# Windowed attention over group-normalised images: the output projection's operands from fp32r to scaled fp16, the output bias moved to ScalarE, and the last VectorE operation made one instruction

**Trace summary.** The page is one execution under the profiler, slowest core; times in us unless marked ns, Lnnn a source line. Parts: engine busy times, 40 slices in busy tenths (PEclk is TensorE's granted clock), DMA queues, the critical chain, the costliest instruction groups (busy, mean ns, idle before and its releaser), DMA issues.

```text
span 3932.4 us, 134126 instructions
## 1 busy us (share of the span) xinstructions
PE 3778.8 (96%) x51712; PEld 2812.8 (72%) x51712; DVE 3103.2 (79%) x5528; ACT 2733.0 (70%) x5124; POOL 2014.2 (51%) x3207
## 2 busy tenths in 40 slices
PE   4999999999999999999999999999999999999998
PEld 3777777777777777777777777777777777777776
DVE  6887878777778878787878877887788777787876
ACT  5776767767676767677776767676767767676774
POOL 4555555545555555555545555555555545555553
PEclk9999999999999999999999999999999999999999
DMA  3554555455555554555555545554555455545544
GB/s 86 131 136 125 135 133 137 126 130 138 134 126 131 142 133 125 130 143 131 128 136 131 134 125 136 134 134 125 136 134 134 127 130 139 133 126 134 141 120 113
DMA packets 248095, 513.40 MB, mean 131 GB/s; under 512 B 58576, under 2 KB 59024, under 8 KB 247440
## 3 DMA queue, kind: packets, MB, share of 16 engines
q1 hardware_dynamic: 247440, 504.40, 50.4%
HBM read 118.31 MB, written 117.44 MB: 60 GB/s over the span
## 4 chain that ended last, share of the span: by engine, by line
PE 78%; DVE 14%; issue 7%; DVEq 0%; SPq 0%; ACT 0%; POOL 0%; DMA 0%; POOLq 0%
PE ps_out L305 21%; PE ps_q L305 13%; PE ps_k L305 13%; PE ps_v L305 11%; PE ps_s L334 10%; PE ps_o L346 9%; DVE half_var L531 6%; DVE sc L581 2%; DVE var L529 2%; DVE x_sb L564 2%; PE ps_tot L393 1%; DVE var L527 1%; DVEq L183 0%; DVE pt_f L594 0%; DVE st L523 0%
## 5 line engine op out<-in xcount | busy, mean ns | idle before, releaser
L648 POOL TENSOR_TENSOR sc<-sc,mx 128x512 f32<-128x512 f32 x512 | 536.5, 1048 | 1044.1 <-DVE mx L588 1044.1
L429 ACT ACTIVATE xn<-x_sb,norm_add,norm_mul 112x128 f32<-112x128 f32 x2048 | 1033.0, 611 | 5.8 <-POOL norm_add L641 5.8
L660 POOL TENSOR_TENSOR sc<-sc,rs 128x512 f32<-128x512 f32 x512 | 537.1, 1049 | 704.4 <-DVE rs L609 700.7
L446 ACT ACTIVATE q_sb<-ps_q 128x512 f32<-128x512 f32 x512 | 305.6, 597 | 846.0 <-PE ps_q L305 845.9
L305 PE MATMUL ps_out<-ohi,wo_s 128*112 128x256 f32 x4096 | 783.7, 293 | 50.1 <-DVE x_sb L564 50.1
L305 PEld LDWEIGHTS ps_out<-ohi,wo_s 128*112 128x112 f32 x4096 | 561.6, 175 | 160.3 <-issue 82.0
L305 PE MATMUL ps_q<-xhi,wqk 112*128 112x512 f16 x2048 | 616.1, 383 | 52.6 <-issue 42.9
L576 DVE TENSOR_TENSOR olo<-ps_o,ohi 128x512 fp32r<-128x512 f32 x512 | 344.7, 673 | 370.0 <-ACT ohi L469 302.6
L305 PE MATMUL ps_k<-xhi,wqk 112*128 112x512 f16 x2048 | 610.5, 380 | 0.0
L334 PEld LDWEIGHTS ps_s<-k_bd,q_sb 128*32 128x32 f32 x16384 | 416.0, 109 | 216.2 <-issue 215.9
L305 PE MATMUL ps_v<-wv_s,xhi 112*128 112x224 f16 x4096 | 563.1, 260 | 0.0
(11 more groups left out here) (67 smaller groups left out, 5661.3 us busy)
## 6 DMA issues: line engine op xcount, KB each, us to landing
k_bd<-k_cut SPq DMA_DIRECT2D x1024, 128.0 KB, 3.3
p_bd<-pt_f SPq DMA_DIRECT2D x2048, 64.0 KB, 2.1
x_sb<-in_x SPq DMA_DIRECT2D x128, 896.0 KB, 6.0
out_y<-x_sb SPq DMA_DIRECT2D x128, 896.0 KB, 4.9
stage<-in_L_conv_Wq SPq DMA_DIRECT2D x2, 98.0 KB
stage<-in_L_conv_Wk SPq DMA_DIRECT2D x2, 98.0 KB
stage<-in_L_conv_Wv SPq DMA_DIRECT2D x2, 98.0 KB
stage<-in_L_conv_Wo SPq DMA_DIRECT2D x8, 24.5 KB
```

The lines of the kernel that those rows point to most:

```text
L429: nc.scalar.activation(xn[:, b % 2, :, c4, :, :, nw].rearrange("p r c q -> p q r c"), x_sb[:, b % XBUFS].rearrange("p ch (nh r w) -> p (ch ...
L648: nc.gpsimd.tensor_tensor(rows, rows, mx[:, t % 2].unsqueeze(2).broadcast_to(by_row), ALU.subtract).then_inc(shifted, 1)
L660: nc.gpsimd.tensor_tensor(rows, rows, rs[:, t % 2].unsqueeze(2).broadcast_to(by_row), ALU.mult).then_inc(probs, 1)
```

**Old kernel.**

| what | value |
|---|---|
| median of 3 runs | 3929.71 us (3928.76 to 3931.02) |
| the profiled execution | 3934.19 us, its span 3932.4 us |
| granted TensorE clock | 0.998 of full speed |
| TensorE matmul busy | 3778.8 us, 96% |
| TensorE weight load busy | 2812.8 us, 72% |
| VectorE busy | 3103.2 us, 79% |
| ScalarE busy | 2733.0 us, 70% |
| GpSimd busy | 2014.2 us, 51% |
| weight loads of the output projection | 128 x 112, fp32r, 4096 + 2048 of them, 175 ns each |
| weight loads of ps_v | 112 x 128, fp16, 98 ns each |
| chain that ended last | TensorE 78%, VectorE 14% |

**Computes.**

```python
def forward(x):                       # x: (128, 224, 32, 32), read by the norm as (B, H, W, C)
    xh = group_norm(x, G=16).transpose(0, 2, 3, 1)
    q, k, v = win(xh @ Wq), win(xh @ Wk), win(xh @ Wv)     # (b, 64, head, 16, 28)
    sim = einsum('bmhid,bmhjd->bmhij', q * scale, k) + pos_emb
    o = einsum('bmhij,bmhjd->bmhid', softmax(sim), v)
    o = unwin(o) @ Wo + bo
    return x + o.transpose(0, 3, 1, 2)
```

**Change tried.** The parts of the output projection's operands become fp16. So that the weights' parts fit that format, `Wo` gets a power-of-two scale from its largest value, as the other weights had; what it is scaled by is undone in the last VectorE operation, whose scalar operand was the bias and is now `out_scale`. The bias is added to `x_sb` in place by ScalarE, in two operations of 112 x 1024 per image, after the image's normalisation and group sums have read it. The last VectorE operation takes both halves of the channels at once: one instruction per step in place of two, ahead of `stat_op` 4.

```diff
-        ohi = sb("ohi", [128, 2, T2 * HG, WIN, WS], F32R)
-        olo = sb("olo", [128, 2, T2 * HG, WIN, WS], F32R)
+        ohi = sb("ohi", [128, 2, T2 * HG, WIN, WS], F16)
+        olo = sb("olo", [128, 2, T2 * HG, WIN, WS], F16)
-        wo_s = sb("wo_s", [128, 2, HG, C], F32R)
+        wo_s = sb("wo_s", [128, 2, HG, C], F16)
...
+            def add_bias(b, ch, i):
+
+                if b is None:
+                    return
+                per_image(act, normed, b, i, G)
+                wait(act, summed, 2 * CH * b + CH, i, 2 * CH * XBUFS)
+                nc.scalar.activation(x_sb[:, b % XBUFS, ch], x_sb[:, b % XBUFS, ch], ACT.Identity,
+                                     bias=bo_sb[:, ch:ch + 1]).then_inc(bias_added, 1)
...
                 normalize(t, 1, i)
+                add_bias(image_at(t, SPLIT_LEAD - 1), 0, i)
+                add_bias(image_at(t, SPLIT_LEAD - 2), 1, i)
...
-            for n, w in enumerate((wqk_f[:, :, 0:256], wqk_f[:, :, 256:512], wv_f)):
+            for n, w in enumerate((wqk_f[:, :, 0:256], wqk_f[:, :, 256:512], wv_f, wo_f)):
...
+            factor(nc.vector.tensor_tensor(out_scale[:, :], unscale[:, 2:3], unscale[:, 3:4], ALU.mult))
+            factor(nc.vector.tensor_scalar(out_scale[:, :], out_scale[:, :], X_SCALE, None, ALU.mult))
...
-            def add_out(g, ch, i):
+            def add_out(g, i):
                 if not is_step(g):
                     return
                 b = g // 4
-                if ch == 0:
-                    per_step(dve, projected, g, i)
+                per_step(dve, projected, g, i)
+                if g % 4 == 0:
+                    per_image(dve, bias_added, b, i, CH)
                 r0 = (g % 4) * T2
-                xr = x_sb[:, b % XBUFS, ch].rearrange("p (nh y) -> p nh y", nh=NW)[:, :, r0 * WW:(r0 + T2) * WW]
+                xr = x_sb[:, b % XBUFS].rearrange("p ch (nh y) -> p (ch nh) y", nh=NW)[:, :, r0 * WW:(r0 + T2) * WW]
                 nc.vector.scalar_tensor_tensor(
-                    xr, ps_out[0:CP, ch * 256:ch * 256 + 256].rearrange("p (nh y) -> p nh y", nh=NW),
-                    bo_sb[:, ch:ch + 1], xr, ALU.add, ALU.add).then_inc(final, 1)
+                    xr, ps_out[0:CP, :].rearrange("p (q y) -> p q y", q=CH * NW),
+                    out_scale[0:CP, :], xr, ALU.mult, ALU.add).then_inc(final, 1)
...
                 stat_op(stat_b, 3, i)
-                add_out(t - FINAL_LAG, 0, i)
+                add_out(t - FINAL_LAG, i)
                 stat_op(stat_b, 4, i)
-                add_out(t - FINAL_LAG, 1, i)
                 stat_op(stat_b, 5, i)
```

More of the change, by code:

```diff
@@ L9 @@
 F32 = mybir.dt.float32
-F32R = mybir.dt.float32r
 I32 = mybir.dt.int32
@@ L111, in build @@
         scale_sb = sb("scale_sb", [128, 1])
[L112 to L116, removed]
+        w_max = sb("w_max", [128, 4])
+        w_top = sb("w_top", [128, 4])
+        w_pow = sb("w_pow", [128, 4], I32)
+        alpha = sb("alpha", [128, 4], I32)
+        unscale = sb("unscale", [128, 4])
+        out_scale = sb("out_scale", [128, 1])
         s_scale = sb("s_scale", [128, 1])
@@ L146, in build @@
         normed = sem("normed")
+        bias_added = sem("bias_added")
         x_hi = sem("x_hi")
@@ L283, in step @@
                 if b is not None:
-                    per_step(sp, final, 4 * b + 3, i, CH)
+                    per_step(sp, final, 4 * b + 3, i)
                     sp.dma_start(out[b + i * XBUFS].rearrange("(ch p) y z -> p ch (y z)", p=CP) if isinstance(i, int)
@@ L380, in step @@
                     per_step(pe, o_lo, g, i)
-                    per_step(pe, final, g - 1, i, CH)
+                    per_step(pe, final, g - 1, i)
                     for ch in range(CH):
@@ L484, in _ @@
             dve.wait_ge(weights_loaded, 16 * N_WEIGHTS)
-            for n, w in enumerate((wqk_f[:, :, 0:256], wqk_f[:, :, 256:512], wv_f)):
-                nc.vector.tensor_reduce(w_max[0:CP, n:n + 1], w, AX.XY, ALU.max,
+            for n, w in enumerate((wqk_f[:, :, 0:256], wqk_f[:, :, 256:512], wv_f, wo_f)):
+                nc.vector.tensor_reduce(w_max[0:w.shape[0], n:n + 1], w, AX.XY, ALU.max,
                                         apply_absolute_value=True).then_inc(w_absmax, 1)
@@ L504, in _ @@
             factor(nc.vector.tensor_tensor(s_scale[:, :], s_scale[:, :], scale_sb[:, :], ALU.mult))
+            factor(nc.vector.tensor_tensor(out_scale[:, :], unscale[:, 2:3], unscale[:, 3:4], ALU.mult))
+            factor(nc.vector.tensor_scalar(out_scale[:, :], out_scale[:, :], X_SCALE, None, ALU.mult))
             factors = alpha[:, :].bitcast(F32)
-            for n, (w, parts) in enumerate(((wqk_f[:, :, 0:256], CP), (wqk_f[:, :, 256:512], CP), (wv_f, CP))):
+            for n, (w, parts) in enumerate(((wqk_f[:, :, 0:256], CP), (wqk_f[:, :, 256:512], CP), (wv_f, CP), (wo_f, 128))):
                 nc.vector.tensor_scalar(w, w, factors[0:parts, n:n + 1], None, ALU.mult).then_inc(w_scaled, 1)
-            nc.vector.tensor_scalar(wo_f, wo_f, unscale[:, 2:3], None, ALU.mult).then_inc(w_scaled, 1)
             dve.wait_ge(w_scaled, 4)
@@ L665, in _ @@
             pool.wait_ge(zeroed, N_ZEROED)
-            pool.wait_ge(w_absmax, 3)
+            pool.wait_ge(w_absmax, 4)
             nc.gpsimd.partition_all_reduce(w_top[:, :], w_max[:, :], 128, bass.bass_isa.ReduceOp.max).then_inc(w_allmax, 1)
```

**Forecast.** TensorE was taken to bound the kernel: 3930 - 155 (fp16 format) - 45 (wait for x_sb) + 2 (scaling Wo) = 3732 us, and with a few us for new waits 3737 us, range 3715 to 3890 us.

**Effect.** Run time went down by 2.8%.

| kernel | median | range | ratio to the kernel before, 95% interval |
|---|---|---|---|
| before | 3930.36 us | 3928.76 to 3931.9 | |
| changed | 3818.14 us | 3817.45 to 3820.44 | 0.9716 (0.9699 to 0.9732) |

The changed kernel is 112 us faster, 2.8%. The forecast was 3737 us, 193 us faster, with a range of 3715 to 3890 us. The time lies in the range, on the right side, but the gain is only 58% of the forecast one.

A forecast was written before the change was run, and what follows sets the result against it.

The forecast's parts named there:

- TensorE as the bound: TensorE's matmuls fill 96% of the span, so only shortening its own stream or a wait of TensorE counts.
- The format's term: Output projection's 12 matmuls per step: fp16 takes them from 1.62 to 1.31 us, about 155 us over 512 steps.
- The weight load as a rival: Output projection's spacing may come from the 112-column weight load, not the format; the 155 us mostly stay, time about 3885 us.
- The wait for the second half of x_sb: TensorE's once-per-image wait for the last VectorE operation, 50 us in all: one instruction ahead of half_var removes 45 us.
- A few us for new waits: Allowance for new waits, as ScalarE gets busier: it takes the sum from 3732 to 3737 us.
- the scaling of Wo: Scaling the output projection's weights adds about 2 us at the start.
- ScalarE's added work: Two operations of about 1.05 us per image, 269 us in all; ScalarE, about 80% busy, should still follow.
- The strongest way to end slower: ScalarE's added operations hold back ohi or k_cut; TensorE waits 256 us in all, time about 3990 us; slower given 0.04.

**Why the prediction was right in its direction and too large in its gain.**

**The main cause.** The change takes time from TensorE in two ways. The fp16 parts shorten the output projection's 12 matmuls from 1.525 to 1.354 us in each of 512 steps, 87 us. The last VectorE operation, now ahead of the small half_var (a step of the group statistics), no longer makes TensorE wait once per image: these gaps went from 57.7 to 0.9 us. These are sums of gaps between the starts of matmuls. Of the 144 us about 28 are given back elsewhere, and 116 us are left in the two traces, 112 us by the medians. With only the parts put back to fp32r the kernel took 3893 us (75 us more than the changed one), with only the last operation put back to two pieces 3873 us (55 us more), and with both undone 3933 us, a ratio of 1.0004 (0.9993 to 1.0015) to the kernel before.

**TensorE as the bound: right.** It was said that only what shortens TensorE's own stream, or a wait of it, counts. VectorE's busy time fell by 63 us and ScalarE's rose by 261 us, and neither shows in the time but through TensorE's gaps. The margin is gone, though: TensorE's share of the chain that ended last fell from 78% to 26%, and with ScalarE's bias operations left out it was 90%.

**The format's term: right in mechanism, mis-sized.** It was put at 0.31 us per step, 155 us, as 1.62 us (135 ns each) down to 1.31 us (110 ns each). The rate after was right: 109 ns per matmul of 256 columns. What it is compared with was wrong. The chain's piece of 1.62 us was divided by 12, but the spacing inside it was 119 ns, as the start times showed. The piece runs from the end of the last ps_o matmul to the end of the last ps_out matmul. So it holds the 0.20 us between the starts of these two groups, which is the same in both kernels, and it holds a longer gap after the first matmul of the group, 0.21 us, which fp16 shortens to 0.15 us but not to 0.11 us. Measured like the 1.62 us, from end to end, the changed kernel's piece is 1.45 us and not 1.31; from the first start to the next group it is 1.354 us against 1.525. So about 10 ns for each of 11 matmuls and 0.06 us at the first gap were to be had: 0.171 us a step, 87 us. The Trainium skill, TensorE: Matmul & The Clock Gate, section Back-to-back issue gap, gives N / 2.4 + 2.5 ns as the isolated gap of a warm matmul of N columns, which makes an estimate of 109.2 ns for 256. The fp16 trace agrees with 109 ns, and the fp32r one lies 10 ns above it.

**The weight load as a rival: fell.** It was said that the spacing might come from the weight load's 112 columns and not from the format. Then fp16 would have kept 119 ns. The loads have 112 columns still, fell from 175 to 129 ns, and the spacing is 109 ns.

**The wait for the second half of x_sb: right.** It was said that the last operation, as one instruction ahead of half_var, would be done some 2 us earlier, and that 45 of TensorE's 50.1 us of waits for it would go. It was done 1.7 us earlier, counted from the last ps_tot matmul, and 48 us went by that view (50.1 to 1.8 us), 57 us by the gaps between starts. The reason is sharper than the prediction had it: half_var, 16 columns wide, took 0.17 us where it did not meet GpSimd's xlo; in every other image it lasts until xlo ends, at the median 0.03 us behind that end in every trace, and all that stands behind it in VectorE's order starts then. With the single operation moved behind it the kernel took 3927 us, slower than with two pieces, though it has one instruction fewer. So it is the place that decides. Two pieces both ahead of half_var were not run, but the changed kernel's trace leaves 0.65 us or more between the single operation and the next ps_out in such a step, and two pieces need about 0.2 us more, an estimate from their 461 and 716 ns. The Trainium skill, SBUF — State Buffer, section Who interferes with whom, says that `tensor_scalar` can take both of VectorE's port pairs, one of which is GpSimd's, and that whoever comes second blocks until the other's instruction ends; the traces agree, with 1.52, 1.79 and 2.05 us for the same half_var as it starts later or earlier, each ending with xlo. The small `tensor_scalar` that makes var does the same: 0.17 us free and else 0.53 us, in 125 of the 128 images with its end at GpSimd's subtraction of the row maximum, 0.03 us behind it at the median. That the port is the reason was not tested apart.

**"A few us for new waits": too small.** What was given back is about 27 us: 14 us more waiting for p_bd (the softmax weights, laid out by DMA for the product with the values), 8 us more lost at half clock, 5 us more at the loop's turn. Another 1 us is the later first matmul, where 2 us were counted for the scaling of Wo. What ScalarE's added work costs is shown: without its two bias operations per image the changed kernel took 3798 us, 21 us less; the waits for p_bd fell from 16.7 to 6.8 us and the time lost at half clock from 16.0 to 7.7 us. With the operations kept, but the parts in fp32r and the last operation in two pieces, the time was that of the kernel before (ratio 1.0004). It is the interplay: they fit while a step lasts 7.25 us and no longer quite fit at 7.07 us. They measured 1.12 us each, 288 us in all, where 1.05 and 269 were counted. The strongest way to end slower was that they hold back ohi or k_cut by 1 us in two steps of four, and TensorE with them, by 256 us. Half of this came: from the last ps_o matmul to the end of ohi it is 2.41 and 2.55 us in two steps of each image, at the median, where it was 1.44 and 1.40 us. But TensorE did not wait for it: its gaps before ps_out are 0.9 us in all.

**What stays open.** The trace's clock record has 11 stretches at the lower level (a granted clock of 0.5, 1.2 GHz) in the changed kernel against 6 before, and 7 without the bias. Apart from one or two in the last 40 us of each span, they all follow a turn of the loop of 24 steps, at which TensorE stands still for 2 to 3 us: the clock falls at the end of such a standstill or within 1.6 us of it. 10 of the 19 turns are followed by one in the changed kernel, 5 before and 5 without the bias. Why one turn is followed by it and another is not was not settled, so neither was it shown that ScalarE's work is what costs these 8 us. Nor was it shown by which path that work delays p_bd. SyncE issues the p_bd transfers behind its waits for the store of an earlier image (557 us in all); with the load of x issued behind them instead of ahead the kernel took 4169 us, because the loads came late, and that settled nothing.

**What to carry to other kernels.**

Read the spacing of matmuls from their starts inside a group, not from a piece of the chain divided by its count: the gaps at the piece's start, which a change of format does not bring down to the inner spacing, made a gain of 87 us look like 155 us. When a tiny operation lasts long, look which engine's operation ends with it, and keep what others wait for ahead of it; here it cost 55 us to have half of the operation behind it and 108 us to have the whole. Work put on an engine with 30% idle time was free at one length of step, and leaving it out gained 21 us once the step was 0.18 us shorter, so price it at the new pace.

**What was unexpected of the hardware.**

A matmul of 256 columns in fp32r is spaced at 119 ns, only 10 ns more than the 109 ns in fp16, though its weight load shows 175 ns against 129 ns. A `tensor_scalar` of 112 x 16 elements took 0.17 us free and up to 2.05 us beside a GpSimd operation of 2.14 us. At each of the 19 turns of the loop of 24 steps TensorE stood still, for 2.3 to 3.1 us in the changed kernel and 2.0 to 2.8 us in the one before, 50 and 45 us in all, with nothing in the trace that it waited for; and behind 10 of these turns in the changed kernel, 5 in the one before, the granted clock fell to 0.5 for a while.
